# First piece's time step of the scan: three VectorE sums become identity products on TensorE, and work at two stage starts is reordered

## The diff under test

In the fourth stage, three VectorE additions over 2048 columns go away. TensorE adds the four terms instead, by products with the identity (16 of 512 columns, half ahead of tile 24 and half ahead of tile 25), and ScalarE copies the sums from PSUM (ahead of tiles 25 and 26). The product `dt * u` moves from ahead of tile 27 as the fourth VectorE block to the only one there. The ScalarE blocks move to other tiles. In the first stage, VectorE forms the first tile's masks and the low parts before the comparison for a later tile that used to stand first.

```diff
-        PE_D = {..., 16: range(20, 22), 18: range(22, 24)}
-        ACT_D = {11: [0, 1], 14: [2, 3], 17: [4], 19: [5, 6], 20: [7, 8], 21: [9, 10], 22: [11, 12]}
-        DVE_D = {24: [0], 25: [1], 26: [2], 27: [3]}
+        PE_D = {..., 16: range(20, 22), 18: range(22, 24), 24: (24, 25), 25: (26, 27)}
+        ACT_D = {11: [0, 1], 15: [2, 3], 17: [4], 19: [5, 6], 21: [7, 8, 9, 10], 23: [11, 12], 25: [13], 26: [14]}
+        DVE_D = {27: [0]}

 # mamba_pe, ahead(k >= 24)
                         else:
-                            p.wait_ge(S["m_dtu"], c * NH + h)
+                            if part is None:
+                                p.wait_ge(S["m_dtu"], c * NH + h)
                     terms = (half(dt4, a, h), lnw[:, h, :], half(dtu4, a, h), ex[:, h, :])
                     for n, term in enumerate(terms):
-                        ins = p.matmul(PS[:, FRONT + b, :], idf[:], term[...], start=(n == 0), stop=(n == 3))
+                        ins = p.matmul(PS[:, front(0 if part is None else h) + b, :], idf[:], term[...], start=(n == 0), stop=(n == 3))

 # mamba_vector, ahead
-                elif k == 0:
-                    v.wait_ge(S["m_sp"], NH)
-                    v.tensor_tensor(ex, halves(dtu4, a), ex, ALU.add).then_inc(S["m_lp"], 1)
-                elif k == 1:
-                    v.wait_ge(S["m_lp"], 1)
-                    v.tensor_tensor(ex, lnw, ex, ALU.add).then_inc(S["m_lp"], 1)
-                elif k == 2:
-                    v.wait_ge(S["m_lp"], 2)
-                    v.sem_inc(S["m_dts"], NH)
-                    v.wait_ge(S["m_dtE"], NH)
-                    v.tensor_tensor(halves(dt4, a), halves(dt4, a), ex, ALU.add).then_inc(S["m_dtc"], NH)
                 else:
                     v.wait_ge(S["m_dtc"], NH)
                     v.tensor_tensor(halves(dtu4, a), halves(dt4, a), halves(u4, a), ALU.mult).then_inc(S["m_dtu"], NH)

 # VectorE, step(it) of the first stage
-                if static is None or static < NT - 4:
+                def over_next():
                     ...
                     compare(1 - g, q)
+                if static is None or 0 < static < NT - 4:
+                    over_next()
                 ...
                     v.tensor_tensor(blocks(s1w, par), ..., ALU.bitwise_and).then_inc(S["a_s1"], 1)
+                    if static == 0:
+                        firstlow(0, y1)
                     v.wait_ge(S["a_s1"], it + 1)
                     v.tensor_tensor(s2w[:, par, :], ..., ALU.bitwise_xor).then_inc(S["a_s2"], 1)
-                if static == 0:
-                    firstlow()
+                    if static == 0:
+                        firstlow(1, y2)
+                        over_next()
```

More of the change, by code:

```diff
@@ L218, in build @@
             "d_tail", "d_chk", "d_prod", "d_x", "d_xTp", "d_xTe",
-            "m_x", "m_u", "m_z", "m_sz", "m_dbc", "m_dbcE", "m_dt", "m_sp", "m_dtu", "m_dtE", "m_dts", "m_dtc", "m_lp", "m_bcS", "m_B0", "m_B1", "m_B2", "m_B3", "m_C0", "m_C1", "m_C2", "m_C3", "m_r",
+            "m_x", "m_u", "m_z", "m_sz", "m_dbc", "m_dbcE", "m_dt", "m_sp", "m_dtu", "m_dtE", "m_dts", "m_dtc", "m_bcS", "m_B0", "m_B1", "m_B2", "m_B3", "m_C0", "m_C1", "m_C2", "m_C3", "m_r",
             "m_dA", "m_dBu", "m_h", "m_st", "m_hC", "m_y", "m_yg", "m_yo", "m_o", "m_var", "m_std", "m_x3", "m_out", "m_s0",
@@ L269, in build @@
         SYNC_AHEAD = 20
-        PE_D = {6: (*range(4), *range(8, 12)), 10: (*range(4, 8), *range(12, 16)), 13: range(16, 20), 16: range(20, 22), 18: range(22, 24)}
-        ACT_D = {11: [0, 1], 14: [2, 3], 17: [4], 19: [5, 6], 20: [7, 8], 21: [9, 10], 22: [11, 12]}
-        DVE_D = {24: [0], 25: [1], 26: [2], 27: [3]}
+        PE_D = {6: (*range(4), *range(8, 12)), 10: (*range(4, 8), *range(12, 16)), 13: range(16, 20), 16: range(20, 22), 18: range(22, 24), 24: (24, 25), 25: (26, 27)}
+        ACT_D = {11: [0, 1], 15: [2, 3], 17: [4], 19: [5, 6], 21: [7, 8, 9, 10], 23: [11, 12], 25: [13], 26: [14]}
+        DVE_D = {27: [0]}
         SYNC_D = {21: [0], 28: [1]}
@@ L416, in ahead @@
                     for n, term in enumerate(terms):
-                        ins = p.matmul(PS[:, FRONT + b, :], idf[:], term[:, b * BANK:(b + 1) * BANK], start=(n == 0), stop=(n == 3))
+                        ins = p.matmul(PS[:, front(0 if part is None else h) + b, :], idf[:], term[:, b * BANK:(b + 1) * BANK], start=(n == 0), stop=(n == 3))
                     if b == TB - 1:
@@ L1543, in _, with firstlow @@
             ch.end(); ch.close()
[L1545 to L1550, removed]
+            def firstlow(k, y):
+                for t in range(NT):
+                    v.wait_ge(S["s_init"], k * NT + t + 1)
+                    v.scalar_tensor_tensor(out=y[:, t, COLS:COLS + D], in0=xs[:, t, :], scalar=Es[:, k, t:t + 1], in1=y[:, t, 0:D], op0=ALU.mult, op1=ALU.subtract).then_inc(S["s_y0"], 1)
             ct = Chain(v, S["g_chain"])
```

## The program it belongs to

```python
x = layernorm(x + L0(x, h0, a, temp, adj))       # attention over adj, two passes: stages 1 and 2
x = layernorm(x + L1(x, adj, weight, bias))      # normalised adjacency: stage 3
x = layernorm(x + L2(x, adj, ...))               # stage 4, then the scan
x = layernorm(x + L3(x, adj, W, B))

# in L2
h = relu(adj @ x @ gcn_w + gcn_b)                # stage 4, 32 tiles of 128 rows
h = layernorm(h) * ln_g + ln_b
u  = silu(conv(h @ w_in[:, :256])); z = h @ w_in[:, 256:]
dbc = u @ w_xp
dt = softplus(dbc[:, :8] @ w_dt + b_dt)          # the time step
hst = exp(dt * A) * hst + dt * B * u             # the scan over the rows
```

## Where the time went without the edit

| what | us |
|---|---|
| median of 3 executions | 1450.39 |
| lowest, highest | 1449.64, 1451.01 |
| the profiled execution's own time | 1450.82 |
| its span in the profile | 1448.9 |
| PE busy | 1245.5 (86%) |
| DVE busy | 1213.3 (84%) |
| ACT busy | 606.4 (42%) |
| POOL busy | 508.7 (35%) |

### Profiler output for the unedited kernel

The page is one execution under the profiler, slowest core; times in us unless marked ns, Lnnn a source line. Parts: engine busy times, 40 slices in busy tenths (PEclk is TensorE's granted clock), DMA queues, the critical chain, the costliest instruction groups (busy, mean ns, idle before and its releaser), DMA issues. The chain is left out here.

```text
span 1448.9 us, 27640 instructions
## 1 busy us (share of the span) xinstructions
PE 1245.5 (86%) x8473; PEld 879.1 (61%) x8473; DVE 1213.3 (84%) x2351; ACT 606.4 (42%) x963; POOL 508.7 (35%) x273
## 2 busy tenths in 40 slices
PE   6399989999799999989999987679779888977664
PEld 3288878888578888878877765423334234333222
DVE  6989979995888888867765556799999999999996
ACT  6555544554111111122221346446726745673432
POOL 0000000000652222212110000188867867786882
PEclk8699999999999999999998998889999999999898
DMA  8379998997678888767766657478978887897992
GB/s 268 109 279 357 352 347 299 355 348 266 213 268 295 294 289 295 262 214 264 259 219 205 204 189 234 154 251 278 311 241 266 296 267 239 287 304 232 285 308 77
DMA packets 99964, 379.58 MB, mean 262 GB/s; under 512 B 11948, under 2 KB 25014, under 8 KB 91702
## 3 DMA queue, kind: packets, MB, share of 16 engines
q1 hardware_dynamic: 95720, 376.72, 76.9%
q10 hardware_dynamic: 4176, 2.10, 0.5%
HBM read 342.56 MB, written 36.21 MB: 261 GB/s over the span
## 5 line engine op out<-in xcount | busy, mean ns | idle before, releaser
L614 POOL TENSOR_TENSOR s2T<-feat,adjt 128x1024 f32<-128x1024 f32 x128 | 386.8, 3023 | 283.8 <-DVE feat L637 159.1
L658 DVE TENSOR_TENSOR_SCAN y<-PS,state,s2T 128x1024 f32<-128x1024 f32 x128 | 299.7, 2342 | 10.1 <-ACT PS L539 9.7
L446 PE MATMUL PS<-mT,idf 128*128 128x512 f32 x350 | 171.9, 621 | 53.7 <-DVE mT L651 53.7
L539 ACT ACTIVATE PS<-y2b,Aneg 128x1024 f32<-128x1024 f32 (+1 forms) x128 | 141.9, 1115 | 157.3 <-DVE y L658 156.1
L1682 DVE SCALAR_TENSOR_TENSOR adjt<-adjt 128x1024 f32<-128x1024 f32 (+1 forms) x96 | 157.7, 1642 | 18.0 <-DVE room L1693 13.6
L1408 ACT ACTIVATE rstd<-mv,sc 128x1 f32<-128x1 f32 x96 | 28.3, 295 | 325.0 <-DVE mv L1688 325.0
L1196 PE MATMUL PS<-y,s1T 128*128 128x262 f16 x1024 | 136.7, 282 | 29.2 <-DVE y L1550 23.0
L446 PEld LDWEIGHTS PS<-mT,idf 128*128 128x128 f32 x350 | 64.3, 196 | 157.4 <-DVE mT L651 93.2
L1393 ACT ACTIVATE mT<-PS 128x1024 fp8e4<-128x1024 bf16 x128 | 124.3, 1024 | 24.4 <-PE PS L1182 24.0
L1302 POOL TENSOR_TENSOR feat<-feat,k 128x1024 f32<-128x1024 f32 x4 | 7.7, 1918 | 348.6 <-DVEq L1674 348.6
L1196 PEld LDWEIGHTS PS<-y,s1T 128*128 128x128 fp8e4 x1024 | 98.5, 100 | 45.0 <-issue 29.7
(11 more groups left out here) (241 smaller groups left out, 1855.5 us busy)
## 6 DMA issues: line engine op xcount, KB each, us to landing
adjt<-scratch_bc SPq DMA_DIRECT2D x256, 512.0 KB, 5.0
adjt<-in_adj_dram SPq DMA_DIRECT2D x32, 2048.0 KB, 10.4
adjt<-in_adj_dram SPq DMA_DIRECT2D x32, 1024.0 KB, 5.2
mT<-scratch_mT SPq DMA_DIRECT2D x64, 512.0 KB, 4.6
adjt<-in_adj_dram SPq DMA_DIRECT2D x64, 512.0 KB, 4.7
scratch_mT<-mT SPq DMA_DIRECT2D x32, 512.0 KB, 10.6
scratch_s1T<-s1T SPq DMA_DIRECT2D x32, 512.0 KB, 9.2
s1T<-scratch_s1T SPq DMA_DIRECT2D x32, 512.0 KB, 3.7
```

The source lines that it names most:

```text
L446: ins = p.matmul(PS[:, sums_at(h) + b, :], idf[:], hC[i % NHC][:, b * BANK:(b + 1) * BANK], start=False, stop=(n == DS - 1))
L539: s.activation(decay(i), half(dt4, a, h), ACT.Exp, scale=Aneg[:, h, n:n + 1]).then_inc(S["m_dA"], 1)
L614: g.tensor_tensor(dBu[:, i % 2, :], half(dtu4, a, h), BC[:, i % NB, 0, :], ALU.mult).then_inc(S["m_dBu"], 1)
L658: v.tensor_tensor_scan(hh[:, i % 4, :], decay(i), dBu[:, i % 2, :], state[:, i:i + 1], ALU.mult, ALU.add).then_inc(S["m_h"], 1)
```

## Expected

Bounds: VectorE at the first stage's start, a ring of TensorE, ScalarE and VectorE in the fourth stage's last third. Terms -6.6 + 6.9 + 2 - 1.3 = +1 us gave 1451.4 us, within 1446.5 and 1455 us 8 times in 10.

## Measured

Slower: a run takes 0.73% more time than it did.

The changed kernel took 1460.6 us (median of 4 executions, 1459.24 to 1462.42) against 1450.7 us before: ratio 1.0073, 95% interval 1.0056 to 1.0091. It is slower by about 10 us, clear of the noise. The profiled execution took 1460.06 us.

A forecast was written before the change was run, and what follows sets the result against it.

The forecast's parts named there:

- no clear change: Whole kernel: a time within 0.2% of the one before, chance 0.46; faster 0.27, slower 0.27.
- VectorE's sums: Fourth stage: removing three VectorE additions of 2.29 us brings at most some 2.2 us each, 6.6 us for three.
- products: Fourth stage, two tiles: sixteen identity products add 6.9 us on TensorE, from four taking 1.72 us.
- slow clock: Fourth stage, ahead of tile 24: after TensorE's gap, part of the new products runs slow, about 2 us.
- ScalarE blocks: Regrouped ScalarE blocks save a table load or two of 1.28 us each; -1.3 us in the sum.
- The wait: Ahead of tile 24: TensorE must wait for ScalarE's logarithm block, which ends some 4 us after it begins.
- The way to a slower end: Fourth stage: both sets of identity products run slow and the wait ahead of tile 24 is whole, about 1456 us.
- longer stall: ScalarE: the merged block stalls one tile longer; no separate size given.
- The first stage: TensorE passes the first tile some 3 us sooner, but waits for the second tile's mask; given nothing.

## Looking back

### Why the prediction was wrong

Predicted were 1451.4 us and no clear change; measured were 1460.6 us. The sum was -6.6 (VectorE's sums) + 6.9 (products) + 2 (slow clock) - 1.3 (ScalarE blocks) = +1 us. The stretch between the square roots of the fourth stage's tiles 13 and 31 (called the stretch, 106.4 us before and 117.2 us after) shows what stood in its place: the products took 15.5 us and not 6.9 + 2, and the regrouped blocks cost 2.1 us and saved nothing. With -6.6 that is +11.0 us, and the stretch grew by 10.7 us.

**Main cause.** The change put eight identity products on TensorE ahead of tile 24, and moved the logarithm block that they wait for (the last ScalarE work on their terms) from ahead of tile 22 to ahead of 23. TensorE works in program order, so it stood 4.0 us at the first product with tile 22's transpose and tile 24's products waiting behind, and then spent 8.6 us on the eight products, the first three of them wholly or partly at the lower clock. So no part of the products ran in idle time. With the logarithm block alone put back ahead of tile 22 the stretch took 6.4 us less; with the products alone moved one tile later, 5.9 us less. Of the 10.7 us that this stretch lost, some 6 us are therefore the place of the first eight products right behind that block (about 4 us by the ratios of the whole kernels). With the other ScalarE blocks put back as well, another 3.6 us went (107.2 us against 110.8 us), and 0.7 us is left between TensorE's products and VectorE's sums. Neither half of the change costs much alone in the stretch: the products with the old blocks 0.7 us, the new blocks with the old sums 2.1 us, both together 10.7 us. The Trainium skill, page "PSUM — Partial Sum Buffer", section "Engine vs sequencer instructions", says that matmuls start and complete in program order; the trace agrees, with a transpose whose rows were ready at 884.41 us and that started at 897.95 us.

**The term that was mis-sized: the products.** The prediction read "four identity products took 1.72 us", so sixteen 6.9 us. The row's count is of listed instructions, and a product of 512 float32 columns is listed twice (the changed kernel issues 64 such products from one line, L419, and its trace has 128 records of it): it was two products in 1.72 us, 0.86 us each. Sixteen take 13.7 us at the full rate and took 15.5 us (8.6 + 6.9). The very same products stood in the chain of the kernel before, for a later piece of the scan, with four products to the row:

```profile
1177.15 3.67 PE PS L417 x8
```

Four times that is 14.7 us. With 13.7 us in the place of 6.9 us the sum would have been 6.8 us higher, about 1458 us; the blocks' term would still have had the wrong sign. Leaving out half of the products gave 6.8 us less in the stretch, which is that rate again (8 x 0.86 = 6.9 us). With the sums on VectorE and all else as changed the stretch took 8.7 us less, and 15.5 - 6.6 is 8.9 us. The Trainium skill, page "FP8 and Floating Point Precision", section "TensorE Precision Notes", has true FP32 go through the array in four passes. The Trainium skill, page "TensorE: Matmul & The Clock Gate", section "Wait — 56ns, not 53.3ns?", gives 215.7 ns from start to start for warm matmuls of 512 columns. From these two pages of the Trainium skill, four passes at that distance are, as an estimate, 0.86 us a product; the trace agrees with 0.86 us.

**The wait and the slow rate: right in kind.** The prediction said that TensorE must wait for the logarithm block ahead of tile 24 and that part of the products would then run slowly, about 2 us. The trace has the wait (4.0 us) and the slow part (8.6 us against 6.9 us for the second set, 1.7 us). It put down no price for the wait itself, and as a term of its own it had none: with the sums on VectorE and the same ScalarE blocks the step from tile 22 to 23 (from one square root to the next) took 8.0 us too, as tile 23 stands behind the logarithm block on ScalarE in any case. What the wait did was to leave the products no idle time to run in. The way to a slower end that the prediction named, about 1456 us with both sets slow and the whole wait added, was nearer in its number, but only the first set ran slow, by 1.7 us, the wait was no added term, and with products of 0.86 us each the number would have been far higher.

**VectorE's three sums: right.** At most 2.2 us each was put down; the step from tile 25 to 26, the one that only lost a sum, went from 6.2 to 4.0 us.

**The ScalarE blocks: wrong in sign.** One or two table loads of 1.28 us were to be saved, net 1.3 us. Ten loads went, and ScalarE's busy time fell by 10.5 us. Time was lost nevertheless: with the sums back on VectorE and only the blocks regrouped, the stretch took 2.1 us more than before. Part of it is the block merged ahead of tile 21, whose longer stall the prediction named and did not price: the steps to tiles 20 and 21 took 13.1 us in the changed kernel and 11.3 us before. The other place is plain in the waits of TensorE, between 828 and 912 us of the changed kernel (columns: total us, times, longest):

```profile
PE PS L419 <- ACT feat L531: 4.0, 1, 4.0
PE PS L403 <- ACT y L492: 3.3, 1, 3.3
```

The second of these is the same trap once more: the gate block (L492, an activation on ScalarE) moved from ahead of tile 14 to ahead of 15, while TensorE's products that wait for it (L403) stayed ahead of 16. Before, that wait isn't in the list. So the step to tile 15 and 16 took 5.9 and 7.3 us where it had been 3.9 and 4.4 us, more than the 3.0 us that the step to tile 14 gained.

**The first stage: nothing was put down, and little came.** As predicted, TensorE got through the first tile some 3 us sooner (3.7 us in the trace, of which 0.8 us was there before the reordered work begins) and then stood at the second tile's mask, 4.2 us in place of 2.4 us. The mask itself gained 0.3 us, in each of the six traces with the reordered start. The fourth stage's first square root came 0.7 to 2.6 us earlier in these six than in the one trace before, so they differ by 1.9 us among themselves; whether more than the 0.3 us is the reordering's doing stays open, as it was not tried alone. It didn't decide the outcome.

### What to carry to other kernels

Ahead of work that is put into another engine's idle time, ask for both ends: where its inputs come from in that engine's order, and what stands behind it in its own. A producer moved by one step, with the consumer left in place, can turn an overlap into a standing engine, and what stands behind it pays. Before a count in a row is used as a price, compare it with the number of operations that the program issues; and look for the same operation elsewhere in the profile: the kernel before had these very products at 3.67 us for four.

### What the runs showed of the hardware that was not expected

- Each float32 product of 512 columns is listed as two instructions; products start 0.86 us apart at the full rate, and 1.7 us at the lower one, while a single record says 0.59 us.
- The eight products behind TensorE's gap of 4.0 us ran in part at the lower clock (granted clock 0.65 and 0.78 in the two stretches of 3 us behind it). Behind a gap of 1.03 us, with the old ScalarE blocks, and behind none, with the logarithm block put back, the granted clock was 1.00 and the eight products took 6.9 us.
- Ten table loads fewer (12.8 us of ScalarE's time) didn't shorten the stretch. Eight of them lay behind tile 23; with the blocks regrouped and the sums on VectorE, tiles 24 to 31 took 45.5 us where they had taken 46.1 us, and the stretch as a whole 2.1 us more.
